# Pairwise bilinear recommender on eight cores: how six couples of embeddings are turned, how layer 2 is ordered, how weights are loaded

## The chip, the cores and the metric

The kernel runs on all 8 cores of one Trainium2 chip, 4 on each of its two dies. Every core computes 256 of the 2048 samples, with the same program and the same weights; the cores don't talk to each other. The time is device microseconds (us) of the slowest core. The median of 3 runs of the kernel before is 193.48 us (193.34 to 194.34).

## What is computed

```python
e = stack([tbl_f[ids[:, f]] for f in range(40)], axis=1)     # 2048 x 40 x 64, gathered
z = einsum('bie,fie,bif->bi', e[:, row], param, e[:, col])   # 780 pairs i < j, a 64 x 64 matrix each
h = concatenate([z, dense_ctx], axis=1)                      # 796
h = maximum(h @ W_top1 + b_top1, 0)                          # 512
h = maximum(h @ W_top2 + b_top2, 0)                          # 256
y = h @ W_top3                                               # 1
```

Everything is 32-bit floating point. One number of z is the bilinear form of two embeddings of a sample with that pair's own matrix.

## The kernel before

**Couples.** The 40 fields are taken two by two, 20 couples. A couple F of all 256 samples stands in `pT[:, F, :]`: 128 partitions (two fields of 64 numbers), 256 samples. Couples 0 to 3 come from small tables by one-hot matmuls on TensorE at the start. Couples 4 to 19 are gathered row by row: GpSimd issues four indirect DMAs a couple (`stage`, L278; two blocks of 128 samples, two fields), with spacing additions (`space`, L287) between them. A gathered block has its samples on the partitions, so it must be turned: TensorE transposes the two blocks into the PSUM tile `turn` (L455, `turn_couple`), ScalarE copies them to `pT` (L326, `take_couple`) and increments `p_ready`.

**Halves.** The 780 pairs are laid out as 100 halves of eight 64 x 64 forms each; two halves are a batch. For a half, TensorE multiplies weights with couples of `pT` into one of three PSUM slots `T` (L479, `bilinear`, four matmuls; each is two machine instructions in the profile), VectorE multiplies `T` with couples of `pT` into `prod` (L421), and TensorE sums `prod` over partitions into `z` (L493, `reduce`, four matmuls a batch). The order on TensorE is written out: the halves one after the other, behind every fourth half the `reduce` of two batches, so that four halves and two batches' sums follow each other as one period. `TURN_AFTER` says behind which half a couple is turned: for couples 11 to 19 three halves ahead of the first half that needs it, `FIRST_HALF` (couple 14: half 45; 15: 52; 16: 60; 17: 68; 18: 76; 19: 85).

**What waits for what.** `bilinear(h)` waits for `prod_ready` of half h-3 (its slot), for the weights, and, at a half that needs a new couple, for `p_ready`. VectorE waits for `T_ready`. `reduce(b)` waits for both of its halves' `prod_ready`; the two batches summed behind half h are those of halves h-5 to h-2. GpSimd's gathers wait for `turned` of five couples earlier.

**Weights.** SyncE loads `w`, a ring of ten batches, two batches in one DMA of 512 KB (`BATCHES_PER_LOAD`), asked for when five batches before have been multiplied; the first two loads don't wait. From batch 20 on the layer-1 weights (256 KB each) and then the rest of the tower's follow behind them on the same queue.

**Tower.** Layer 1 (`layer1`, L518) is summed on TensorE at the end, ScalarE makes `h1` (L368), layer 2 (L558) goes through the four blocks k of `h1` and, for each, the two blocks m of the sums; ScalarE makes `h2` (L372), and two matmuls give the output (L564).

Of the kernel before, what the change touches and what calls it, by code (L numbers as in the profile page):

```python
# [12 lines left out]
P = 128  # L13
FIELDS, E = 40, 64
COUPLES = FIELDS // 2
# [9 lines left out]
LOOKED_COUPLES = [0, 1, 2, 3]  # L25
# [2 lines left out]

ONEHOTS = 16
T_SLOTS, W_RING, PROD_RING = 3, 10, 4  # L30
BATCHES_PER_LOAD = 2

SHARED = 4
EAGER_LOADS, LOADED_AHEAD = 4, 5
# [4 lines left out]
AHEAD = 5  # L39
# [47 lines left out]
NEEDS = [max(max(m, j // 2) for tiles in units_of(h) for m, j in tiles) for h in range(HALVES)]  # L87
FIRST_HALF = [min(h for h in range(HALVES) if NEEDS[h] >= F) for F in range(COUPLES)]
OVER = COUPLES
TURN_AFTER = {}  # L90
for F in range(COUPLES):
    TURN_AFTER.setdefault(max(-1, FIRST_HALF[F] - 1 - (EARLY_LEAD if F < LATE_FROM else LEAD)), []).append(F)


def build(B, CTX, table_rows, H1, H2):
# [5 lines left out]
    BLOCKS = B // P  # L101
    M1, M2 = H1 // P, H2 // P
# [20 lines left out]
    with ctx:  # L123
        def sb(name, shape, dt=F32):
            return ctx.enter_context(nc.sbuf_tensor(name, shape, dt))
# [4 lines left out]
        def sem(name):  # L130
            return ctx.enter_context(nc.semaphore(name))
# [15 lines left out]
        onehot = sb("onehot", [P, ONEHOTS, 2 * B])  # L147
        stage = sb("stage", [P, len(GATHERED_COUPLES), BLOCKS, 2, E])
        pT = sb("pT", [P, COUPLES + 1, B])
        w = sb("w", [P, W_RING, WCOLS])  # L150
        prod = sb("prod", [P, PROD_RING, 2, 2, UNITS_PER_HALF, B])
        zs = sb("zs", [P, GROUPS, UNIT])
# [61 lines left out]
        gathered = [sem(f"gathered{i}") for i in range(len(GATHERED_COUPLES))]  # L214
        turned = sem("turned")
        p_ready = sem("p_ready")
        w_loaded = [sem(f"w_loaded{i}") for i in range(W_RING // BATCHES_PER_LOAD)]
        T_ready = sem("T_ready")
        prod_ready = sem("prod_ready")
# [3 lines left out]
        h1_ready = sem("h1_ready")  # L223
# [43 lines left out]
        @block.gpsimd  # L267
        def _(pool):
            pool.memset(space[:, 0, :], 0.0).then_inc(space_cleared, 1)
            pool.wait_ge(space_cleared, 1)  # L270
            pool.wait_ge(ids_loaded, 16)
            for n, F in enumerate(GATHERED_COUPLES):
                if n >= AHEAD:
                    pool.wait_ge(turned, n - AHEAD + 1)
                for c in range(BLOCKS):
                    for x in range(2):
                        f = 2 * F + x
                        pool.indirect_dma_start(  # L278
                            out=stage[:, n, c, x, :], out_offset=None, in_=tables[f][:, :],
                            in_offset=bass.IndirectOffsetOnAxis(ap=idx[:, c, ORDER[f]:ORDER[f] + 1], axis=0),  # L280
                        ).then_inc(gathered[n], 16)
                        k = 2 * BLOCKS * n + 2 * c + x
                        if k < UNSPACED:
                            continue
                        if k > UNSPACED:
                            pool.wait_ge(spaced, k - UNSPACED)  # L286
                        pool.tensor_tensor(space[:, 1, :], space[:, 0, :], space[:, 0, :], ALU.add  # L287
                                           ).then_inc(spaced, 1)

        @block.scalar  # L290
        def _(act):
# [28 lines left out]
            def take_couple(F):  # L320

                if F in LOOKED_COUPLES:
                    act.wait_ge(onehot_used, SLICES // SHARED * (LOOKED_COUPLES.index(F) + 1))
                else:
                    act.wait_ge(turned, GATHERED_COUPLES.index(F) + 1)
                act.copy(pT[:, F, :], turned_values(F)).then_inc(p_ready, 1)  # L326
                if F == COUPLES - 1:
                    act.copy(pT[0:E, OVER, :], turned_values(F)[E:P, :]).then_inc(p_ready, 1)

            def take_z(g):  # L330

# [24 lines left out]
            for h in range(-1, HALVES):  # L356
                for b in reduced_after(h):
                    if (b + 1) % SLOTS == 0:
                        take_z(b // SLOTS)
                for F in TURN_AFTER.get(h, ()):  # L360
                    if F not in LOOKED_COUPLES:
                        take_couple(F)
            take_z(GROUPS - 1)
            act.wait_ge(tower_loaded, 32)
            for m in range(M1):
# [12 lines left out]
        def _(dve):  # L378
# [37 lines left out]
            for h in range(HALVES):  # L416
                b, half = divmod(h, 2)
                dve.wait_ge(T_ready, h + 1)
                if half == 0 and b >= PROD_RING:
                    dve.wait_ge(reduced, b - PROD_RING + 1)  # L420
                dve.tensor_tensor(prod[:, b % PROD_RING, half, :, :, :],  # L421
                                  T_slot(h).rearrange("p (t v n) -> p t v n", t=2, v=UNITS_PER_HALF),
                                  couples_of(h), ALU.mult).then_inc(prod_ready, 1)

        @block.tensor
        def _(pe):
# [125 lines left out]
            layer1(FULL_GROUPS - 1, 1)  # L552
            layer1(FULL_GROUPS, 0)
            pe.wait_ge(tower_loaded, 32)
            for k in range(M1):
                pe.wait_ge(h1_ready, k + 1)
                for m in range(M2):
                    mm = pe.matmul(h2_sums[m], w2[:, k, P * m:P * (m + 1)], h1[:, k, :],  # L558
                                   start=(k == 0), stop=(k == M1 - 1))
                    if k == M1 - 1:  # L560
                        mm.then_inc(h2_summed, 1)
# [77 lines left out]
```

## Time and profile before

| | |
|---|---|
| median of 3 runs | 193.48 us |
| profiled execution, its own time | 193.47 us |
| its span on the slowest core (core 3) | 191.9 us |
| spans of the eight cores | 190.7 to 191.9 us |
| TensorE (PE) busy | 185.3 us, 97% |
| VectorE (DVE) busy | 130.8 us, 68% |
| GpSimd (POOL) busy | 94.9 us, 49% |
| ScalarE (ACT) busy | 27.2 us, 14% |
| TensorE's granted clock | 1.0 on seven cores, 0.999 on one |

PE is TensorE's matmuls, PEld its weight loads, SP is SyncE, which issues DMAs. "L455" is line 455 of the kernel. Matmuls are pipelined and their ends are modelled, so a busy TensorE isn't one at its peak. The chain of waits is followed back from the last instruction; "issue" in it is time in which nothing that the profile shows was waited for. Time idle on an engine that isn't the bottleneck costs nothing by itself.

### The profile page before, as it was taken

To read this page: it belongs to the slowest core of one execution; us is meant where nothing else is said; L and a number is where in the kernel's file an instruction comes from. 1 tells how busy PE (TensorE), PEld (TensorE's weight loads), DVE (VectorE), ACT (ScalarE), POOL (GpSimd) and SP (SyncE) were. 2 spreads that over 40 slices of the span, in tenths; PEclk is the share of its full clock that TensorE was granted. 3 is DMA by queue.
4 is the path that set the end of the run, shared out by engine and by line. 5 is a ranking of instruction groups with operands and counts; after the bars stand their busy time and mean duration, and the time that the engine had idled before them with its cause. 6 is when DMAs were issued, how large, how long until landed. Compare 5 with 4: busy or idle time off the path is not lost.

```text
span 191.9 us, 3962 instructions; the slowest of 8 cores (190.7 to 191.9 us)
## 1 busy us (share of the span) xinstructions
PE 185.3 (97%) x1470; PEld 115.9 (60%) x1470; DVE 130.8 (68%) x129; ACT 27.2 (14%) x56; POOL 94.9 (49%) x130
## 2 busy tenths in 40 slices
PE   6998999999997999999999999999999999999995
PEld 5466775566544655466555576555666555587682
DVE  2599286976677677977779877779877779850000
ACT  4869410000000001000000000100001000010032
POOL 2888888998888888988888800000000000000000
PEclk9999999999999999999999999999999999999999
DMA  5894156224441454668543223332033300000000
GB/s 79 234 285 153 21 162 204 66 87 133 130 119 35 130 180 138 187 230 268 160 132 86 75 103 113 109 108 77 37 111 113 109 0 3 0 0 3 0 0 0
DMA packets 8654, 20.05 MB, mean 105 GB/s; under 512 B 2239, under 2 KB 2384, under 8 KB 8636
## 3 DMA queue, kind: packets, MB, share of 16 engines
q1 hardware_dynamic: 6274, 17.56, 28.4%
q0 software_dynamic: 2048, 2.10, 6.0%
q8 instruction: 12, 0.20, 0.5%
q10 hardware_dynamic: 314, 0.14, 0.3%
q14 instruction: 6, 0.05, 0.1%
HBM read 19.80 MB, written 0.00 MB: 103 GB/s over the span
## 4 chain that ended last, share of the span: by engine, by line
PE 67%; POOL 24%; DMA 4%; issue 3%; ACT 0%; POOLq 0%; ACTq 0%
PE T L479 37%; PE z L493 18%; POOL stage L278 16%; POOL space L287 8%; PE T L518 7%; DMA stage<-tbl,idx 3%; PE turn L455 2%; PE T L558 2%; PE z L500 1%; DMA idx<-ids 1%; PE T L564 1%; PE z L505 0%; ACT h L372 0%; POOLq L286 0%; ACT y_sb L375 0%
## 5 line engine op out<-in xcount | busy, mean ns | idle before, releaser
L421 DVE TENSOR_TENSOR prod<-T,pT 128x1024 f32<-128x1024 f32 x100 | 115.9, 1218 | 35.5 <-PE T L479 29.7
L479 PE MATMUL T<-pT,w 64*128 64x256 f32 x800 | 97.5, 388 | 0.0
L479 PEld LDWEIGHTS T<-pT,w 64*128 64x128 f32 x800 | 74.2, 186 | 27.9 <-issue 21.8
L278 POOL DMA_INDIRECT stage<-tbl,idx x64 | 61.8, 965 | 12.9 <-POOL space L287 9.2
L493 PE MATMUL z<-prod,consts_sb 128*32 128x512 f32 x384 | 46.2, 598 | 0.0
L287 POOL TENSOR_TENSOR space<-space 128x200 f32<-128x200 f32 x61 | 32.7, 536 | 1.1
L493 PEld LDWEIGHTS z<-prod,consts_sb 128*32 128x32 f32 x384 | 10.0, 109 | 22.3 <-issue 22.3
L326 ACT COPY pT<-turn 128x256 f32<-128x256 f32 x16 | 6.0, 372 | 101.0 <-PE turn L455 83.1
L441 PE MATMUL T<-onehot,looked_tables 125*64 125x256 f32 x128 | 15.0, 382 | 1.4 <-ACT onehot L317 0.7
L389 DVE TENSOR_SCALAR onehot<-ids_everywhere,row_of_sb 125x512 f32<-125x512 f32 x24 | 13.5, 637 | 2.2 <-issue 2.2
L441 PEld LDWEIGHTS T<-onehot,looked_tables 125*64 125x64 f32 x128 | 10.4, 136 | 5.9 <-issue 3.6
L518 PE MATMUL T<-zs,w_sb 128*128 128x256 f32 x56 | 12.6, 383 | 0.0
L518 PEld LDWEIGHTS T<-zs,w_sb 128*128 128x128 f32 x56 | 10.5, 190 | 2.1 <-issue 0.7
L334 ACT COPY zs<-z 128x512 f32<-128x512 f32 (+1 forms) x4 | 2.1, 532 | 46.9 <-PE z L493 35.9
L455 PEld LDWEIGHTS turn<-consts_sb,stage 128*128 128x128 f32 x32 | 3.2, 140 | 9.0 <-issue 9.0
L455 PE MATMUL turn<-consts_sb,stage 128*128 128x128 f32 x32 | 7.0, 300 | 1.1 <-DMA stage<-tbl,idx 1.1
L528 PE MATMUL T<-zeros 128*128 128x256 f32 x12 | 4.9, 569 | 1.7 <-DVE zeros L406 1.7
L309 ACT ACTIVATE distance<-ids_everywhere,row_of_sb 125x512 f32<-125x512 f32 x8 | 5.4, 722 | 0.1
L317 ACT ACTIVATE onehot<-distance,ones 125x512 f32<-125x512 f32 x8 | 5.3, 712 | 0.0
L528 PEld LDWEIGHTS T<-zeros 128*128 128x128 f32 x12 | 3.2, 283 | 2.5 <-issue 1.9
L558 PE MATMUL T<-h,w_sb 128*128 128x256 f32 x16 | 3.7, 384 | 0.0
L558 PEld LDWEIGHTS T<-h,w_sb 128*128 128x128 f32 x16 | 3.0, 190 | 0.6 <-issue 0.2
(32 smaller groups left out, 19.0 us busy)
## 6 DMA issues: line engine op xcount, KB each, us to landing
w<-param SPq DMA_DIRECT2D x25, 512.0 KB
looked_tables<-tbl SPq DMA_DIRECT2D x8, 224.0 KB
w_sb<-w SPq DMA_DIRECT2D x7, 256.0 KB
stage<-tbl,idx POOLq DMA_INDIRECT x64
w_sb<-w SPq DMA_DIRECT2D x1, 512.0 KB
looked_tables<-tbl SPq DMA_DIRECT2D x8, 26.0 KB
consts_sb<-consts ACTq DMA_DIRECT2D x1, 111.0 KB
idx<-ids SPq DMA_DIRECT2D x1, 40.0 KB, 2.0
```

The costliest lines, as they stand in the source:

```text
L278: pool.indirect_dma_start(out=stage[:, n, c, x, :], out_offset=None, in_=tables[f][:, :], in_offset=bass.IndirectOffsetOnAxis(ap=idx[:, c, ...
L287: pool.tensor_tensor(space[:, 1, :], space[:, 0, :], space[:, 0, :], ALU.add).then_inc(spaced, 1)
L326: act.copy(pT[:, F, :], turned_values(F)).then_inc(p_ready, 1)
L389: dve.tensor_scalar(onehot[0:SLICE_ROWS, i % ONEHOTS, :], ids_everywhere[0:SLICE_ROWS, n, :], row_of[:, t:t + 1], None, ALU.is_equal).then ...
L421: dve.tensor_tensor(prod[:, b % PROD_RING, half, :, :, :], T_slot(h).rearrange("p (t v n) -> p t v n", t=2, v=UNITS_PER_HALF), couples_of( ...
L441: mm = pe.matmul(turned_values(F)[E * x:E * (x + 1), :], looked_tables[0:SLICE_ROWS, 2 * n + x, t, :], onehot[0:SLICE_ROWS, i % ONEHOTS, B ...
L455: mm = pe.transpose(turn[:, P * c:P * (c + 1)], stage[:, n, c, :, :].rearrange("p x e -> p (x e)"), ident)
L479: mm = pe.matmul(T_slot(h)[:, UNIT * t + B * v:UNIT * t + B * (v + 1)], w[rows, b % W_RING, cols], pT[rows, couple, :], start=True, stop=True)
L493: mm = pe.matmul(z[32 * v:32 * v + 32, :].rearrange("p (t n) -> p t n", t=2), sel(s), prod[:, b % PROD_RING, half, :, u, :], start=(s == 0 ...
L518: mm = pe.matmul(h1_sums[:, B * m:B * (m + 1)], w1[:, k, P * m:P * (m + 1)], zs[:, g, B * t:B * (t + 1)], start=(k == 0 and B * m % UNIT = ...
L528: pe.matmul(T_slot(1)[:, 0:B], zeros[:, 0:P], zeros[:, :], start=True, stop=True)
L558: mm = pe.matmul(h2_sums[m], w2[:, k, P * m:P * (m + 1)], h1[:, k, :], start=(k == 0), stop=(k == M1 - 1))
```

## The change

There are three edits.

1. Couples 14 to 19 aren't turned by TensorE. Behind its multiplication of half FIRST_HALF - 6, VectorE transposes the couple's `stage` by squares of 32 x 32 into a new tile `squares` (one instruction, 128 x 256). That leaves the 32 squares of the two blocks turned in themselves but in the wrong places. ScalarE puts them where they belong in `pT` with 16 copies, each of two squares (32 partitions, 2 x 32 elements), and increments `p_ready` with the last. Couple 19's second place, `OVER`, is then copied from `pT` and not from PSUM. `squares` has two buffers; from couple 16 on the transpose also waits for the copies of two couples earlier. GpSimd's wait for `turned` ends at the ten couples that TensorE still turns.
2. Layer 2 goes through the blocks of `h1` for the first block of its sums, and then again for the second.
3. `BATCHES_PER_LOAD` is 1: 50 loads of 256 KB, each with its own wait on SyncE and its own semaphore of ten, laid out batch by batch in memory. The first four loads don't wait.

```diff
-BATCHES_PER_LOAD = 2
+BATCHES_PER_LOAD = 1
...
+BLOCKS_FROM, BLOCKS_LEAD, SQUARE = 14, 5, 32
+BLOCKS_AFTER = {FIRST_HALF[F] - 1 - BLOCKS_LEAD: F for F in range(BLOCKS_FROM, COUPLES)}
 TURN_AFTER = {}
-for F in range(COUPLES):
+for F in range(BLOCKS_FROM):
...
+        squares = sb("squares", [P, 2, BLOCKS, P])
...
-                    pool.wait_ge(turned, n - AHEAD + 1)
+                    pool.wait_ge(turned, min(n - AHEAD + 1, BLOCKS_FROM - len(LOOKED_COUPLES)))
...
+            def place_squares(F):
+
+                act.wait_ge(squares_turned, F - BLOCKS_FROM + 1)
+                places = pT[:, F, :].rearrange("p (c r n) -> p c r n", c=BLOCKS, n=SQUARE)
+                for a in range(P // SQUARE):
+                    for r in range(P // SQUARE):
+                        placed = act.copy(places[SQUARE * a:SQUARE * (a + 1), :, r, :],
+                                          squares[SQUARE * r:SQUARE * (r + 1), F % 2, :,
+                                                  SQUARE * a:SQUARE * (a + 1)])
+                placed.then_inc(p_ready, 1)
                 if F == COUPLES - 1:
-                    act.copy(pT[0:E, OVER, :], turned_values(F)[E:P, :]).then_inc(p_ready, 1)
+                    act.wait_ge(p_ready, COUPLES)
+                    act.copy(pT[0:E, OVER, :], pT[E:P, F, :]).then_inc(p_ready, 1)
...
+                if h in BLOCKS_AFTER:
+                    place_squares(BLOCKS_AFTER[h])
...
+                if h in BLOCKS_AFTER:
+                    F = BLOCKS_AFTER[h]
+                    dve.wait_ge(gathered[GATHERED_COUPLES.index(F)], 16 * 2 * BLOCKS)
+                    if F - BLOCKS_FROM >= 2:
+
+                        dve.wait_ge(p_ready, F - 1)
+                    dve.transpose(squares[:, F % 2, :, :].rearrange("p c f -> p (c f)"),
+                                  stage[:, GATHERED_COUPLES.index(F), :, :, :].rearrange("p c x e -> p (c x e)")
+                                  ).then_inc(squares_turned, 1)
...
-            for k in range(M1):
-                pe.wait_ge(h1_ready, k + 1)
-                for m in range(M2):
+            for m in range(M2):
+                for k in range(M1):
+                    if m == 0:
+                        pe.wait_ge(h1_ready, k + 1)
```

On TensorE, between the z sums behind half 49 and half 52, the first half of couple 15, there stands before (a row is one matmul, or as many as its x says):

```order
L493 MATMUL z<-prod,consts_sb 32x512 [waits prod_ready]
L493 MATMUL z<-prod,consts_sb 32x512 x3
L455 MATMUL turn<-consts_sb,stage 128x128 [waits p_ready,gathered11]
L455 MATMUL turn<-consts_sb,stage 128x128
L479 MATMUL T<-pT,w 128x256 [waits prod_ready]
L479 MATMUL T<-pT,w 128x256 x3
L479 MATMUL T<-pT,w 128x256 [waits prod_ready]
L479 MATMUL T<-pT,w 128x256 x3
L479 MATMUL T<-pT,w 128x256 [waits w_loaded3,prod_ready,p_ready]
```

and now:

```order
L522 MATMUL z<-prod,consts_sb 32x512 [waits prod_ready]
L522 MATMUL z<-prod,consts_sb 32x512 x3
L508 MATMUL T<-pT,w 128x256 [waits w_loaded5,prod_ready]
L508 MATMUL T<-pT,w 128x256 x3
L508 MATMUL T<-pT,w 128x256 [waits prod_ready]
L508 MATMUL T<-pT,w 128x256 x3
L508 MATMUL T<-pT,w 128x256 [waits w_loaded6,prod_ready,p_ready]
```

The two turning matmuls are gone, the wait for `p_ready` stands where it stood, and every batch has a wait for its own weights.

On ScalarE, from couple 4's copy to the last of the z copies, there stands before:

```order
L326 COPY pT<-turn 128x256 x9
L334 COPY zs<-z 128x512
L326 COPY pT<-turn 128x256 x4
L334 COPY zs<-z 128x512
L326 COPY pT<-turn 128x256 x3
L328 COPY pT<-turn 64x256
```

and now:

```order
L332 COPY pT<-turn 128x256 x9
L352 COPY zs<-z 128x512
L332 COPY pT<-turn 128x256
L340 COPY pT<-squares 32x2x32 x64
L352 COPY zs<-z 128x512
L340 COPY pT<-squares 32x2x32 x32
L346 COPY pT<-pT 64x256
```

Six copies of a couple became 96 of two squares, and the z copy of the second group stands behind the copies of couple 17.

On VectorE, around the multiplication of half 46, there stands now (before, the same rows without the transpose):

```order
L441 TENSOR_TENSOR prod<-T,pT 128x1024 [waits T_ready]
L441 TENSOR_TENSOR prod<-T,pT 128x1024 [waits T_ready,reduced]
L450 STREAM_TRANSPOSE squares<-stage 128x256 [waits gathered11]
L441 TENSOR_TENSOR prod<-T,pT 128x1024 [waits T_ready]
L441 TENSOR_TENSOR prod<-T,pT 128x1024 [waits T_ready,reduced]
```

The transpose of couple 15 stands between the multiplications of halves 46 and 47.

## Rows read from the trace of the kernel before

**Rows 1.** The page: TensorE's busy us, share of the span, instructions.
```profile
PE 185.3 (97%) x1470; PEld 115.9 (60%) x1470; DVE 130.8 (68%) x129; ACT 27.2 (14%) x56; POOL 94.9 (49%) x130
```

**Rows 2.** Chain of waits in order of time: start us, us, what.
```profile
55.07 5.25 DMA stage<-tbl,idx
...
98.84 0.37 PE turn L455 x2
99.21 3.76 PE T L479 x32
102.97 1.85 PE z L493 x16
...
188.74 0.14 issue
```

**Rows 3.** Timeline, VectorE and TensorE: start us, us, engine, line, count [idle before].
```profile
94.48 4.62 DVE L421 TENSOR_TENSOR prod<-T,pT 128x1024 f32<-128x1024 f32 x4 [1.23 <-PE T L479]
...
99.14 3.83 PE L479 MATMUL T<-pT,w 64*128 64x256 f32 x32
...
100.46 4.62 DVE L421 TENSOR_TENSOR prod<-T,pT 128x1024 f32<-128x1024 f32 x4 [1.36 <-PE T L479]
...
106.07 4.62 DVE L421 TENSOR_TENSOR prod<-T,pT 128x1024 f32<-128x1024 f32 x4 [0.99 <-PE T L479]
```

**Rows 4.** Timeline, TensorE, core 3: the turn of couple 11.
```profile
60.45 0.41 PE L455 MATMUL turn<-consts_sb,stage 128*128 128x128 f32 x2 [1.14 <-DMA stage<-tbl,idx]
```

**Rows 5.** Timeline, TensorE, core 7: the turn of couple 11.
```profile
59.85 0.44 PE L455 MATMUL turn<-consts_sb,stage 128*128 128x128 f32 x2
```

**Rows 6.** Cores: span and mean granted clock.
```profile
core 3: 191.9 us, clock 1.000
...
core 7: 191.3 us, clock 1.000
```

**Rows 7.** Groups by line: shapes, count | busy us, mean ns | idle before, releasers.
```profile
L421 DVE TENSOR_TENSOR prod<-T,pT 128x1024 f32<-128x1024 f32 x100 | 115.9, 1218 | 35.5 <-PE T L479 29.7 <-issue 5.4
...
L287 POOL TENSOR_TENSOR space<-space 128x200 f32<-128x200 f32 x61 | 32.7, 536 | 1.1
...
L389 DVE TENSOR_SCALAR onehot<-ids_everywhere,row_of_sb 125x512 f32<-125x512 f32 x24 | 13.5, 637 | 2.2 <-issue 2.2
...
L406 DVE MEMSET zeros<- 128x256 f32 x1 | 0.3, 272 | 0.0
```

**Rows 8.** Tile stage: gathers, ns min/median/max, first and last start us.
```profile
L278 POOL DMA_INDIRECT stage<-tbl,idx x64: 940/958/1222, 3.9 to 108.3; - x64
```

**Rows 9.** Groups by line and shape, ScalarE.
```profile
L326 ACT COPY pT<-turn 128x256 f32<-128x256 f32 x16 | 6.0, 372 | 101.0 <-PE turn L455 83.1 <-issue 17.8
...
L334 ACT COPY zs<-z 128x512 f32<-128x512 f32 x3 | 1.8, 585 | 35.9 <-PE z L493 35.9
...
L340 ACT CAST ids_as_floats<-looked_ids_sb 1x512 fp32r<-1x512 int32 x2 | 1.2, 615 | 0.0
```

**Rows 10.** Timeline, ScalarE: two pairs of copies that follow each other.
```profile
9.20 0.56 ACT L298 COPY ids_everywhere<-T 125x512 f32<-125x512 f32 x1
9.66 0.58 ACT L298 COPY ids_everywhere<-z 125x512 f32<-125x512 f32 x1
...
146.71 0.37 ACT L326 COPY pT<-turn 128x256 f32<-128x256 f32 x1 [12.28 <-PE turn L455]
147.11 0.37 ACT L328 COPY pT<-turn 64x256 f32<-64x256 f32 x1
```

**Rows 11.** Timeline: the end of layer 2.
```profile
188.26 0.91 ACT L372 ACTIVATE h<-T,small_sb 128x256 f32<-128x256 f32 x2 [2.27 <-PE T L558]
...
189.28 0.11 PEld L564 LDWEIGHTS T<-h,small_sb 128*1 128x1 f32 x2 [0.32 <-issue]
```

**Rows 12.** Windows of 1 us: engines' busy us, PEclk, DMA share, GB/s.
```profile
56.00:57.00 1.00, 1.00 (x14) 0.51 (x8) 0.31 (x1) 0.00 (x0) 0.82 (x3) 1.00 0.94 311
...
71.00:72.00 1.00, 1.00 (x12) 0.89 (x12) 0.86 (x1) 0.28 (x1) 0.82 (x3) 1.00 0.98 369
```

More of the change, by code:

```diff
@@ L216, in build @@
         p_ready = sem("p_ready")
+        squares_turned = sem("squares_turned")
         w_loaded = [sem(f"w_loaded{i}") for i in range(W_RING // BATCHES_PER_LOAD)]
```

## The prediction

> **What bounds the kernel now.** I read the page's busy shares first: TensorE is busy 185.3 of 191.9 us [rows 1]. So a microsecond is won only where TensorE has less to do or waits less. The chain of waits, in order of time, then shows how its stretches follow: from 61 us on it is TensorE alone, four halves of the bilinear sums (32 machine instructions, 3.76 us), the sums over z of two batches (16 instructions, 1.85 us), and, where a couple is turned, 0.37 us of "turn" between them [rows 2]. A period is 3.76 + 1.85 = 5.61 us, and one half 0.94 us.
>
> The timeline shows VectorE beside it: four multiplications in 4.62 us, 1.155 us each, and 5.61 - 4.62 = 0.99 us of idle in a period without a turn [rows 3]. Before 61 us the chain runs over GpSimd's gathers instead: a gather of couple 11 issued at 55.07 lands 5.25 us later [rows 2], and TensorE, which wants to turn that couple, waits 1.14 us for it [rows 4]. Core 7 turns the same couple at 59.85 without a wait [rows 5]; its span is 191.3 us, that of core 3, the slowest, 191.9 [rows 6].
>
> All sums are made against the profiled execution, 193.47 us: 191.9 of span and 1.6 around it. The median of the runs is 193.48, so nothing is to be converted. A measurement of this kernel can tell about 0.5%, 1.0 us, from no change.
>
> **Part 1, six turns leave TensorE.** Couples 14 to 19 were turned by two matmuls each. Their 0.37 us lies on the chain each time [rows 2], and nothing of TensorE's takes their place: 6 x 0.37 = 2.22 us off. This holds only as long as what replaces the turn comes in time.
>
> **Part 2, the replacement.** It is a path of its own: VectorE's multiplication of half FIRST-6, VectorE's transpose behind it, 16 copies on ScalarE, the increment of p_ready, and TensorE's first half of that couple. How much room is there? Take couple 15. VectorE starts half 46 at 94.48 and is done after 1.22 us, at 95.70 (the mean of one is 1218 ns) [rows 3, 7]. TensorE starts half 52, the third of the burst that begins at 99.14, at 99.14 + 2 x 0.94 = 101.02 [rows 3]. The turn of 0.37 us in between is gone, so the room is 101.02 - 0.37 - 95.70 = 4.95 us. All six couples have the same distance of six halves.
>
> The transpose takes 256 elements of each of 128 partitions, from SBUF to SBUF, and the trace has no transpose. Bounds: 0.27 us, the memset of the same shape, which only writes, and 1.22 us, the multiplication of 1024 elements, four times as many [rows 7]. The line through the operation from SBUF over 512 elements (0.637 us) and that multiplication, 1.13 ns an element, gives 0.637 - 256 x 0.00113 = 0.35 us for 256; I take 0.40, as the bound above is the far one. On VectorE itself it lies in the 0.99 us of idle: the last of the four multiplications ends at 105.08 + 0.40 = 105.48, and the next burst's first starts at 106.07 [rows 3]. Four of the six transposes stand behind a burst's first multiplication and delay its second, on which the later of the two z sums waits; that one starts 0.93 us into the z stretch of 102.97, at 103.9, and the second multiplication would end at 100.46 + 2.31 + 0.4 = 103.2 [rows 2, 3]. Price on VectorE: 0, as long as a transpose stays under about 0.9 us. The transpose also waits for its gather, with the multiplications queued behind it. The 64 gathers run from 3.9 to 108.3 us, 1.66 us apart [rows 8]; couple 14's last, the 44th, is issued at 75, with the longest landing above it is there by 81, and VectorE comes to it at about 85: 0.
>
> A copy moves 64 elements per partition, 32 partitions to 32 others, SBUF to SBUF. Copies from PSUM take 0.372 us for 256 elements and 0.585 for 512, 0.83 ns an element; the cast from SBUF takes 0.615 for 512 [rows 9]. So 0.615 - 448 x 0.00083 = 0.242 us for 64. Do neighbours overlap? The copy at 9.66 starts 0.10 us before the one at 9.20 has ended; both stand on the same partitions. The copy at 147.11, which reads and writes from other partitions than the one before, starts 0.03 us after its end [rows 10]. Nearly every one of the 16 changes its partitions, so I take no overlap: 16 x 0.242 + 15 x 0.025 = 4.25 us. Bounds: with the overlap, 16 x 0.15 = 2.4 us; at the price of the whole 256-element copy, 16 x 0.40 = 6.4 us. For a handover from one engine to the next I take the 0.14 us between ScalarE's h2 and TensorE behind it [rows 2], twice.
>
> The Trainium skill speaks against this part: "VectorE: DVE Perf Modes", section on the TRN2 errata, says that an instruction of ScalarE or VectorE with its source in SBUF pays a fixed extra cost, so that many small tiles pay it each time, and advises 512 elements or more. By its ScalarE row (224 cycles plus the elements, at 1.2 GHz) a copy of 64 would be 0.240 us, an estimate, and 16 with the same gaps 4.2 us; the cast of 512 would be 0.613, and the trace has 0.615 [rows 9]. By it the sum below stays as it is.
>
> The path then takes 0.40 + 0.14 + 4.25 + 0.14 = 4.93 us against 4.95 of room. It arrives on time with nothing to spare. The small terms may err by 0.1 us either way, and only lateness counts, so I put 0.05 us on each couple, 0.3 us in all. It is paid once per couple and not carried on, as seven to nine halves lie between two couples.
>
> **Part 3, weights one batch at a time.** The same bytes come in 50 transfers of 256 KB, not 25 of 512. A partition's row is 2 KB now, as in the layer-1 weights, which are issued from 68 us on: from 71 to 72 us, where they run, the DMA engines move 369 GB/s at a share of 0.98, against 311 at 0.94 from 56 to 57, where weights in 4 KB rows run [rows 12]. So the smaller row is not dearer. Every second batch is requested two halves later than before, still ten halves (14 us) ahead of its use, so the added waits of TensorE are satisfied when it comes to them: 0. What may be won is the gather: the weights that run from 56 us on, ahead of couple 11's last gather, are half as many, and the other half is requested only when half 23 is done, about 58. I expect the wait of 1.14 us to go. The slowest core is then one like core 7, which didn't wait: 191.9 - 191.3 = 0.6 us off the time [rows 6]. Bounds: 0, if the landing is late for another reason, and 1.0 us lost, if the second half meets it.
>
> **Part 4, layer 2's order.** The sums of m = 0 end 1.8 us sooner, but the output needs h2 of m = 1 as well, whose matmuls end when they did. ScalarE's two activations took 0.91 us from 188.26, and the second product's weights were loaded at 189.28, 0.11 us behind them [rows 11]. Only the first product moves ahead, and the second still starts at 189.3. I take 0; bounds 0.1 either way.
>
> **The sum.** 193.47 - 2.22 + 0.3 - 0.6 - 0 = 190.95, rounded to 191.0 us.
>
> **Rivals.** (a) The gather wait stays: 193.47 - 2.22 + 0.3 = 191.6 us. For it: the landing took 5.25 us, more than the weights ahead of it explain. (b) The copies are dear, and the kernel is slower. The place is TensorE's wait for p_ready at six first halves; the price is 16 times what a copy with its gap costs above 0.267 us, six times. The 2.8 us won elsewhere are eaten where a couple is late by 0.47 us, at (4.95 - 0.68 + 0.47) / 16 = 0.296 us a copy; at 0.33 us the path takes 5.96, 1.0 us too long, 6 us in all: 193.47 - 2.82 + 6.0 = 196.7 us. For it: the trace has no copy of so few elements. Against: the part per element comes from two lengths of the same copy. (c) The transpose costs as much as a multiplication, 1.2 us: the path is 0.8 us longer, 4.7 us in all, and the time is 195.4 us. (d) The transpose waits for GpSimd. The three transposes before 109 us run beside GpSimd's spacing additions of 0.54 us [rows 7, 8]; a wait for one of them makes three couples late by 0.5 us: 191.0 + 1.5 = 192.5 us. Against it: of the 35.5 us that VectorE's multiplications waited, 29.7 are put down to TensorE and none to GpSimd [rows 7]. The Trainium skill, "SBUF — State Buffer", section "SBUF: two separate sides", has a port pair that VectorE and GpSimd share, as an exclusive lock for some VectorE operations from SBUF; no row here shows it.
>
> **Chances.** The sum as it stands, 190.2 to 191.5: 0.50. (a): 0.16. (d): 0.05, half of it faster. (b) at 0.28 to 0.30 us a copy, which ends within 0.5% of before: 0.10; dearer: 0.14. (c): 0.05. So faster by over 0.5% (under 192.5) 0.68, within 0.5% 0.13, slower 0.19. For 8 in 10 the range may leave out the dear ends of (b) and (c) and no more; it runs from 190.2, both gains in full and no lateness, to 194.2.
>
> **What would show it.** Right: 20 instructions of "turn" and not 32, ScalarE's new copies near 0.24 us and 4.2 us from first to last, no idle of TensorE before the first halves of couples 14 to 19, no wait at couple 11, layer 2's end unchanged. Wrong: TensorE idle behind ScalarE's p_ready at six places, or VectorE's idle per period gone.

## The result, and the profile after

The median of the changed kernel is 191.18 us (190.49 to 191.49, 4 runs), that of the kernel before beside it 193.68 us (193.34 to 194.34, 4 runs). The ratio is 0.9862 with an interval of 0.9821 to 0.9902, so 1.9 to 3.5 us faster. A second comparison further down gives 0.9866 (0.9812 to 0.9919). The profiled execution took 190.97 us; 191.0 was predicted. The ratios leave disturbed runs out, so they need not be the quotients of the medians.

The page of the kernel after, busy shares, and the issues of the weights. The rows answer to [rows 1]: TensorE has 12 instructions and 0.8 us of work less, ScalarE 90 instructions and 21.6 us more.

```profile
PE 184.5 (98%) x1458; PEld 114.3 (60%) x1458; DVE 132.9 (70%) x135; ACT 48.8 (26%) x146; POOL 94.6 (50%) x130
...
w<-param SPq DMA_DIRECT2D x50, 256.0 KB, 2.8
```

The 0.8 us is less than six turns because the two pages show different cores, and the core shown after had slower matmuls at its start (below): from the first bilinear half on core 5 is busy 2.14 us less than core 3 before, and ahead of it 1.35 us longer.

The chain of waits of the kernel after, in order of time (start us, us, what), on its slowest core, core 5:

```profile
1.08 3.60 DMA looked_ids_sb<-looked_ids
7.06 2.00 PE T L557 x4
9.07 15.09 PE T L470 x128
24.15 1.95 PE T L508 x16
...
92.40 3.76 PE T L508 x32
96.16 1.85 PE z L522 x16
98.01 3.75 PE T L508 x32
...
182.38 3.56 PE T L588 x16
...
186.03 0.48 ACT h L392
...
```

Against [rows 2], two things are gone: the 0.37 us of "turn" between a z stretch and the next four halves, and the gather in the middle (55.07 before). From 7 us on the chain is TensorE, but for about a microsecond of ScalarE at the end. What sits at its head now counts: the first bilinear half starts at 24.15 here.

The timeline of the kernel after, core 5, around couple 15 (start us, us, engine, line, count [idle before]):

```profile
93.65 1.23 DVE L441 TENSOR_TENSOR prod<-T,pT 128x1024 f32<-128x1024 f32 x1 [1.10 <-PE T L508]
...
94.79 0.43 DVE L450 STREAM_TRANSPOSE squares<-stage 128x256 f32<-128x256 f32 x1
...
95.15 3.45 DVE L441 TENSOR_TENSOR prod<-T,pT 128x1024 f32<-128x1024 f32 x3
95.31 4.05 ACT L340 COPY pT<-squares 32x64 f32<-32x64 f32 x16 [6.14 <-DVE squares L450]
...
97.94 2.86 PE L508 MATMUL T<-pT,w 64*128 64x256 f32 x24
```

This is the new path. VectorE's transpose starts before the multiplication ahead of it has ended (93.65 + 1.23 = 94.88). ScalarE's 16 copies run from 95.31 to 99.36. TensorE's burst from 97.94 goes through them without an idle stretch; the half that needs couple 15 starts at 99.77 in the trace.

The groups by line of the kernel after (count | busy us, mean ns | idle before, releasers), to be held against [rows 7, 9]:

```profile
L441 DVE TENSOR_TENSOR prod<-T,pT 128x1024 f32<-128x1024 f32 x100 | 116.0, 1215 | 29.7 <-PE T L508 29.5
...
L508 PE MATMUL T<-pT,w 64*128 64x256 f32 x800 | 97.4, 388 | 0.0
...
L340 ACT COPY pT<-squares 32x64 f32<-32x64 f32 x96 | 23.2, 242 | 42.9 <-DVE squares L450 41.8
...
L484 PE MATMUL turn<-consts_sb,stage 128*128 128x128 f32 x20 | 4.4, 301 | 0.0
...
L450 DVE STREAM_TRANSPOSE squares<-stage 128x256 f32<-128x256 f32 x6 | 2.6, 434 | 0.0
```

The row to read first is L508: TensorE's idle time ahead of its 800 sums is 0.0, so no half waited for a couple. The copies' mean is 242 ns, the number in the prediction.

**A measure that leaves the start out.** The eight cores begin their first half between 21.7 and 24.1 us, and not the same cores in each run. So I subtract: from the first matmul of the bilinear sums to the end of the core's span. Before, this is 167.25 to 167.32 us on the three cores without a gather wait, and up to 170.0 on those with one. After, it is 165.06 to 165.15 on five cores, and 165.4 to 165.5 on three that waited 0.2 to 0.3 us for a gather. Between cores without waits the difference is 2.2 us; from here on such ranges are those of the cores that didn't wait for a gather. The slowest core's account then closes: before 23.4 + 168.5 = 191.9 (core 3, with its wait of 1.14 [rows 4]), after 24.1 + 165.1 = 189.2: turns -2.2, the wait -1.2, a later start +0.7, together -2.7 us of span.

### The profile page after: what moved, and what is told of

Its sections match the earlier page's. It is cut to its first block, busy times and chain, and to the rows that moved or that the text cites. A ratio compares the mean times of both kernels' runs of the same rounds, so it can differ in the third digit from the quotient of the medians.

```text
span 189.2 us, 4106 instructions; the slowest of 8 cores (187.0 to 189.2 us)
## 1 busy us (share of the span) xinstructions
PE 184.5 (98%) x1458; PEld 114.3 (60%) x1458; DVE 132.9 (70%) x135; ACT 48.8 (26%) x146; POOL 94.6 (50%) x130
## 4 chain that ended last, share of the span: by engine, by line
PE 95%; DMA 2%; ACT 1%; issue 0%; ACTq 0%
PE T L508 50%; PE z L522 24%; PE T L470 8%; PE T L547 7%; PE turn L484 2%; DMA looked_ids_sb<-looked_ids 2%; PE T L588 2%; PE T L557 1%; PE z L529 1%; ACT ids_as_floats L358 1%; PE T L564 0%; PE T L594 0%; PE z L534 0%; ACT h L392 0%; ACT y_sb L395 0%
## 5 line engine op out<-in xcount | busy, mean ns | idle before, releaser
L508 PE MATMUL T<-pT,w 64*128 64x256 f32 x800 | 97.4, 388 | 0.0
L508 PEld LDWEIGHTS T<-pT,w 64*128 64x128 f32 x800 | 74.3, 186 | 30.8 <-issue 24.8
L340 ACT COPY pT<-squares 32x64 f32<-32x64 f32 x96 | 23.2, 242 | 42.9 <-DVE squares L450 41.8
L332 ACT COPY pT<-turn 128x256 f32<-128x256 f32 x10 | 3.7, 372 | 45.4 <-PE turn L484 45.4
L470 PEld LDWEIGHTS T<-onehot,looked_tables 125*64 125x64 f32 x128 | 9.4, 146 | 5.9 <-issue 1.6
L557 PE MATMUL T<-zeros 128*128 128x256 f32 x12 | 5.8, 656 | 1.8 <-DVE zeros L426 1.8
L557 PEld LDWEIGHTS T<-zeros 128*128 128x128 f32 x12 | 3.7, 326 | 2.9 <-issue 2.2
L484 PE MATMUL turn<-consts_sb,stage 128*128 128x128 f32 x20 | 4.4, 301 | 0.0
L484 PEld LDWEIGHTS turn<-consts_sb,stage 128*128 128x128 f32 x20 | 2.0, 140 | 3.8 <-issue 3.8
```

The source lines that it names most:

```text
L340: placed = act.copy(places[SQUARE * a:SQUARE * (a + 1), :, r, :], squares[SQUARE * r:SQUARE * (r + 1), F % 2, :, SQUARE * a:SQUARE * (a + 1)])
L470: mm = pe.matmul(turned_values(F)[E * x:E * (x + 1), :], looked_tables[0:SLICE_ROWS, 2 * n + x, t, :], onehot[0:SLICE_ROWS, i % ONEHOTS, B ...
L484: mm = pe.transpose(turn[:, P * c:P * (c + 1)], stage[:, n, c, :, :].rearrange("p x e -> p (x e)"), ident)
L508: mm = pe.matmul(T_slot(h)[:, UNIT * t + B * v:UNIT * t + B * (v + 1)], w[rows, b % W_RING, cols], pT[rows, couple, :], start=True, stop=True)
L557: pe.matmul(T_slot(1)[:, 0:B], zeros[:, 0:P], zeros[:, :], start=True, stop=True)
```

## The experiments

### The turns alone, put back

e2 keeps the small loads and layer 2's order, but turns couples 14 to 19 on TensorE again.

```diff
-BLOCKS_FROM, BLOCKS_LEAD, SQUARE = 14, 5, 32
+BLOCKS_FROM, BLOCKS_LEAD, SQUARE = COUPLES, 5, 32
...
-                    pool.wait_ge(turned, min(n - AHEAD + 1, BLOCKS_FROM - len(LOOKED_COUPLES)))
+                    pool.wait_ge(turned, n - AHEAD + 1)
...
+                if F == COUPLES - 1:
+                    act.copy(pT[0:E, OVER, :], turned_values(F)[E:P, :]).then_inc(p_ready, 1)
```

> The changed kernel with all sixteen gathered couples turned by TensorE again; the loads and layer 2's order stay as changed. Theory (each of the six turns lay on TensorE's chain at 0.37 us, and nothing took its place): 191.2 + 2.2 = 193.4 us, 0.37 us of turn six times in the chain. Rival (part of the gain comes from elsewhere, VectorE's or ScalarE's new work being paid for): 192.5 us or less.

Timeline of TensorE, e2, core 0:

```profile
95.79 1.92 PE L524 MATMUL z<-prod,consts_sb 128*32 128x512 f32 x16
97.64 0.44 PE L486 MATMUL turn<-consts_sb,stage 128*128 128x128 f32 x2
98.01 3.83 PE L510 MATMUL T<-pT,w 64*128 64x256 f32 x32
```

The turn stands between the z sums and the next halves again, 98.01 - 97.64 = 0.37 us. The ratio to before is 0.9985 (0.9952 to 1.0017), the median 192.78 us where 193.4 was expected, and from first half to end the cores take 167.25 to 167.33 us: the six turns are worth 2.2 us, 0.37 each, with nothing lost to what replaces them.

### The path's reserve, taken away

e4 lets VectorE's transpose come one half later, five halves ahead of the couple's use and not six.

```diff
-BLOCKS_FROM, BLOCKS_LEAD, SQUARE = 14, 5, 32
+BLOCKS_FROM, BLOCKS_LEAD, SQUARE = 14, 4, 32
```

> The changed kernel with VectorE's transpose one half later, five halves ahead of the couple's first half and not six. The path through VectorE and ScalarE then starts one multiplication, 1.155 us, later. In the changed kernel it arrives 0.41 us before TensorE's first matmul for four couples and 0.24 for two; with 0.14 us of handover the spare time is 0.27 and 0.10. Theory (lateness is paid in full, once per couple): 4 x 0.89 + 2 x 1.05 = 5.7 us, 196.9 us, and TensorE idle before six first halves. Rival (TensorE makes it up in the next period): under 193 us.

Waits of TensorE, e4, core 1 (us in total, times, longest):

```profile
PE T L508 <- ACT pT L340: 4.7, 6, 1.0
```

Timelines of ScalarE and TensorE, e4, core 0:

```profile
96.50 4.05 ACT L340 COPY pT<-squares 32x64 f32<-32x64 f32 x16 [7.18 <-DVE squares L450]
...
97.99 2.00 PE L508 MATMUL T<-pT,w 64*128 64x256 f32 x16
100.69 2.00 PE L508 MATMUL T<-pT,w 64*128 64x256 f32 x16 [0.70 <-ACT pT L340]
```

TensorE now waits for the copies at each of the six couples: 0.70 us at four, 0.96 or 0.97 at couples 14 and 19. From first half to end it takes 170.6 us, 5.5 more than the changed kernel, and the ratio to before is 1.0188 (1.0143 to 1.0233), 197.1 us of 193.5, where 196.9 was expected. So lateness isn't made up later; it is paid once per couple and nearly in full (5.5 of the 5.7 us worked out beforehand), which is the mechanism of rival (b). Of the 5.5 us the rows show 4.7 as idle; the ends of matmuls are modelled, and where the rest stands isn't resolved.

The run also gives the price of a handover. The last copy ends in the trace at 100.54, TensorE goes on at 100.69: 0.144 us, within 2 ns on every couple and core. With that, the changed kernel's spare can be read. Its copies end 0.41 us before TensorE's half at couples 15 to 18, and 0.24 at 14 and 19, so 0.27 and 0.10 us were left. Divided by 16 copies, the path at couples 14 and 19 breaks at 6 ns more a copy.

### The copies in another order

e7 exchanges the two loops around the copies, so that neighbours share the partitions that they read and change those that they write; in the changed kernel it is the other way round.

```diff
-                for a in range(P // SQUARE):
-                    for r in range(P // SQUARE):
+                for r in range(P // SQUARE):
+                    for a in range(P // SQUARE):
```

> The changed kernel with the loops of the 16 copies exchanged: four copies in a row read the same partitions and write others. Theory 1 (a change of the partitions that are read keeps a copy from starting before the one ahead has ended): 12 of 16 copies start 0.1 us before the end of the one ahead, 0.15 us apart, 4 stay 0.254 apart, and the first copy's start to the last one's end is 2.7 us, not 4.05. Theory 2 (a change of either side does it): 4.05 us. The time stays at 191.2 us in both, since the path isn't late.

Timeline of ScalarE, e7, core 6:

```profile
94.89 4.05 ACT L340 COPY pT<-squares 32x64 f32<-32x64 f32 x16 [6.15 <-DVE squares L450]
```

On the core shown sixteen copies take 4.05 us in both orders, so each starts 254 ns after the one before, 12 ns behind its end. From first half to end: 165.06 to 165.13 us, as in the changed kernel; the time of its one run is 190.44 us. Neither side alone decides whether copies overlap. Neighbours that share both sides weren't tried.

### One and two couples more

e5 hands over couple 13 as well, e6 couples 12 and 13.

```diff
-BLOCKS_FROM, BLOCKS_LEAD, SQUARE = 14, 5, 32
+BLOCKS_FROM, BLOCKS_LEAD, SQUARE = 13, 5, 32    # e5; 12 in e6
```

> The changed kernel with couple 13 turned by VectorE and ScalarE too, seven couples in all. Its gather lands at about 71 us and VectorE comes to it at about 74; its path has more than 5 us of room. Theory (each turn taken from TensorE is worth 0.37 us as long as its path is in time): from the first half to the end 165.1 - 0.37 = 164.75 us on a core without waits, and the time 0.4 us under the changed kernel. Rival (the earlier couples run into the gathers): VectorE waits for the gather, TensorE idle, 165.1 us or more.

> The changed kernel with couples 12 and 13 turned by VectorE and ScalarE too, eight couples in all. The gather of couple 12 lands at 63.5 to 64.7 us and VectorE comes to it at about 66. Theory: from the first half to the end 165.1 - 0.74 = 164.4 us without waits, and the time 0.7 us under the changed kernel, 190.4 us. Rival (the gather lands after VectorE has come to it on some cores, and the multiplications behind it wait): 165 us or more there.

Timelines of VectorE and TensorE, e5, core 1:

```profile
104.17 1.22 DVE L441 TENSOR_TENSOR prod<-T,pT 128x1024 f32<-128x1024 f32 x1 [1.35 <-PE T L508]
105.31 0.43 DVE L450 STREAM_TRANSPOSE squares<-stage 128x256 f32<-128x256 f32 x1
105.67 1.18 DVE L441 TENSOR_TENSOR prod<-T,pT 128x1024 f32<-128x1024 f32 x1
...
102.49 2.86 PE L508 MATMUL T<-pT,w 64*128 64x256 f32 x24
105.54 0.70 PE L508 MATMUL T<-pT,w 64*128 64x256 f32 x4 [0.19 <-DVE prod L441]
```

Groups by line, e6:

```profile
L484 PE MATMUL turn<-consts_sb,stage 128*128 128x128 f32 x16 | 3.5, 300 | 0.0
```

e5 takes 164.92 to 165.03 us from first half to end (median 190.14 us, ratio 0.9841, 0.9793 to 0.9889), only 0.1 to 0.2 less than the changed kernel where one turn should give 0.37. Its trace shows one new idle stretch: at 105.54 TensorE waits 0.19 us for VectorE's product that ran from 104.17. That product stands ahead of the transpose, so the transpose didn't push it back. It started 0.54 us behind the end of its half's matmuls (103.63), where the same product of the kernel after starts 0.19 us behind (104.87 and 104.68); what held VectorE for the other 0.35 us isn't shown, and I leave it open. It isn't a semaphore that came late: the product's last wait ended at 103.77, and it starts 0.40 us behind that. The same product, that of half 54, starts 0.40 us behind its last wait on all eight cores, which come to it at times up to 1.7 us apart, and no other product of this run or of the kernel after starts more than 0.2 us behind its own. That speaks for a place in VectorE's program and against something that another engine does. e6 has no such wait and takes 164.21 to 164.32, 0.85 less for two turns (0.74); the other 0.1 us isn't explained. It is the best kernel of this study: 189.77 us (189.21 to 190.95), ratio 0.982 (0.9776 to 0.9865), which overlaps with that of the changed kernel.

### The loads alone, added and taken back

e8 is the kernel before with the small loads only. e10 and e1 are the changed kernel with two batches a load again. e9 is the changed kernel once more, on the same chip as e8 and e10.

```diff
-BATCHES_PER_LOAD = 2
+BATCHES_PER_LOAD = 1     # e8; the reverse in e1 and e10
```

> The changed kernel with two batches per weight load again. Theory (the half-size transfers ahead of couple 11's last gather are what brought its landing forward): the landing of couple 11 goes back from 55.5 to 57.9 us after the span's start (changed kernel, all cores) to 58 to 60, TensorE waits up to 1.5 us for it again on several cores, and the time is 0.3 to 0.6 us above the changed kernel's 191.2: 191.5 to 191.8 us. Rival (the wait went because of chance in the start, the load size does nothing): landings stay under 58, no wait over 0.3 us on any core, 191.2 us.

> The kernel before with one part of the change alone: the weights come one batch per transfer; six late turns stay on TensorE and layer 2 keeps its order. Theory (the prediction's part 3): couple 11's last gather lands 1 to 2 us earlier than before, no core waits for it, from the first bilinear half to the end every core takes 167.25 to 167.35 us as the kernel before does on cores that don't wait, and the slowest core, and with it the time, gains 0.6 us: 0.997 of before. Rival (the slowest core is the one whose first half starts last, and its gathers are in time anyway): the waits go, but the time gains 0 to 0.2 us, 0.999 to 1.000 of before. Second rival (more transfers cost TensorE waits for weights elsewhere): over 167.4 us from first half to end and a ratio over 1.000.

> The changed kernel as it is, beside the two others of this call on the same chip, so that the worth of the loads is read from two pairs: before against loads alone, and two per load against this one. Theory: 0.986 of before, 165.05 to 165.5 us from the first bilinear half to the end. If the loads are worth 0.6 us, two per load stands 0.003 above this ratio; if the rival holds, 0 to 0.001 above it.

> The changed kernel with two batches per transfer again, as the kernel before has them; the turns on VectorE and ScalarE and layer 2's new order stay. Theory: cores whose first half starts early wait 0.7 to 2.2 us for the gathers of couples 9 and 11, cores that start late don't; the time is 0.6 us above that of the changed kernel in this call, a ratio 0.003 higher. Rival (the late starters set the time): 0 to 0.2 us above it, a ratio at most 0.001 higher.

TensorE at couple 11, timeline, e10, core 0, and a couple earlier, couple 9, e1, core 7:

```profile
58.89 0.41 PE L484 MATMUL turn<-consts_sb,stage 128*128 128x128 f32 x2 [1.01 <-DMA stage<-tbl,idx]
```

```profile
47.81 0.41 PE L484 MATMUL turn<-consts_sb,stage 128*128 128x128 f32 x2 [2.19 <-DMA stage<-tbl,idx]
```

The same place in e8, core 0, which has the small loads:

```profile
59.62 0.44 PE L455 MATMUL turn<-consts_sb,stage 128*128 128x128 f32 x2
```

These two cores 0 don't come to the gather at the same time: e8's starts its first half at 23.75 us, e10's at 21.8. On core 7 of e8, which starts at 21.5, TensorE comes to couple 11 at 57.46 and waits 0.24 us, against 57.88 and 1.01 on core 0 of e10.

| | couple 11's last gather lands | longest waits for gathers | ratio to before | worth of the loads |
|---|---|---|---|---|
| before | 58.3 to 60.3 us | 1.8 us | | |
| e8, loads alone | 57.1 to 58.0 | 0.35 | 0.9953 (0.9921 to 0.9985) | 0.9 us (0.3 to 1.5) |
| e2, loads and layer 2 | 57.1 to 57.9 | 0.32 | 0.9985 (0.9952 to 1.0017) | 0.3 us (-0.3 to 0.9) |
| after; e9 | 55.5 to 57.9; 57.2 to 58.3 | 0.34; 0.72 | 0.9862; 0.9866 | |
| e1, two a load | 58.1 to 59.3 | 2.2 | 0.9893 (0.9866 to 0.9921) | 0.6 us, against after |
| e10, two a load | 58.0 to 60.2 | 1.8 | 0.9882 (0.9831 to 0.9932) | 0.3 us, against e9 |

The effect is shown in both directions: with small loads the gathers of couple 11 land 1 to 2 us sooner and the waits shrink, on every kernel that has them; with large ones both come back. That it comes from fewer weights ahead of the gather is argued and not shown by itself. The small loads cost nothing elsewhere: the cores of e8 that don't wait for a gather take 167.26 to 167.35 us from first half to end, as before. In time it is worth something between 0.3 and 0.9 us. Only e8's interval excludes zero by itself; the 0.6 us of e1 is the difference of two comparisons, each with a kernel before of its own. The waits stand on cores whose first half starts early (core 0 of e10 at 21.8 us); the cores that start after 23.2 don't wait in e1 and e10, because they come to the gathers later. So part of the waits was hidden behind the late starters, which is what the rival said, but not all: with large loads the turns bring 2.1 us (e1, 0.0107 of 193.5) and 2.3 (e10, 0.0118 of 193.7), with small ones 2.6 to 2.7.

The slowest core in each of the two profiles with large loads lost more than its wait. On core 7 of e1 the z sums behind couple 9's turn took 3.37 us, the next ones 1.93; the second fence is the granted clock of that core, in tenths, in 40 equal slices of the span:

```profile
49.41 3.37 PE L522 MATMUL z<-prod,consts_sb 128*32 128x512 f32 x16
...
56.93 1.93 PE L522 MATMUL z<-prod,consts_sb 128*32 128x512 f32 x16
```

```profile
PEclk9999999999699999999999999999999999999999
```

The trace's clock records give 0.50 from 49.0 to 52.4 us, behind the wait of 2.19 us; on core 4 of e10 they give 0.50 from 48.9 to 52.3, behind a wait of 1.77. From first half to end these cores take 3.9 and 3.4 us more than one without a wait, about 1.7 us beyond the wait itself. Core 2 of e10 waited 1.51 us and kept 1.00, so not every wait is followed by the fall, and that the wait causes it is likely but not shown.

### Layer 2 in its old order

```diff
-            for m in range(M2):
-                for k in range(M1):
-                    if m == 0:
-                        pe.wait_ge(h1_ready, k + 1)
+            for k in range(M1):
+                pe.wait_ge(h1_ready, k + 1)
+                for m in range(M2):
```

> The changed kernel with layer 2 in the old order, blocks of h1 outside and blocks of its sums inside. Theory (the output needs the second block's sums, which end at the same time in either order): from layer 2's first matmul to the end of the output copy 5.45 us, as in both kernels, and 191.2 us within 0.1. Rival (the new order saves the first output product, 0.4 us): 191.6 us.

Timeline of TensorE's end, e3, core 3:

```profile
182.89 3.69 PE L587 MATMUL T<-h,w_sb 128*128 128x256 f32 x16
186.86 1.02 PE L593 MATMUL T<-h,small_sb 128*1 128x256 f32 x4 [0.28 <-ACT h L392]
```

The same of the kernel after, core 5:

```profile
182.24 3.69 PE L588 MATMUL T<-h,w_sb 128*128 128x256 f32 x16
185.86 0.59 PE L594 MATMUL T<-h,small_sb 128*1 128x256 f32 x2
186.64 0.59 PE L594 MATMUL T<-h,small_sb 128*1 128x256 f32 x2 [0.19 <-ACT h L392]
```

The order splits the output's four instructions in two pairs, and the last pair starts 4.40 us after layer 2's first matmul in the new order; in the old one all four end 186.86 + 1.02 - 182.89 = 4.99 us after it, in the new one 186.64 + 0.59 - 182.24 = 4.99. It is worth nothing: e3 takes 165.05 to 165.12 us from first half to end, and its ratio is 0.989 (0.9833 to 0.9946).

### The start

Since the slowest core is now simply the one that starts its first half last, I tried to make all start early. In e9 the cores differ already at the products of zeros that stand between the ids and the one-hot sums. Timeline of TensorE, e9, core 5 and then core 0:

```profile
6.04 1.13 PE L557 MATMUL T<-zeros 128*128 128x256 f32 x4
7.63 14.06 PE L470 MATMUL T<-onehot,looked_tables 125*64 125x256 f32 x128 [0.46 <-DVE onehot L409]
```

```profile
6.35 2.07 PE L557 MATMUL T<-zeros 128*128 128x256 f32 x4
8.36 15.46 PE L470 MATMUL T<-onehot,looked_tables 125*64 125x256 f32 x128
```

The same four instructions take 1.13 us on one core and 2.07 on the other, while the granted clock of both stretches reads 1.00. On core 0 that isn't a measurement: a view counts a stretch without a clock record as 1.00, and core 0's records begin at 11.3 us, core 5's at 5.8. My theory was that a longer run of zeros ahead of the ids would bring all cores to the faster pace. e11 puts ten there instead of eight; e12 does so on top of e6.

```diff
-WARM_UP, STAY_WARM = 4, 2
+WARM_UP, STAY_WARM = 5, 2
```

> The changed kernel with ten products of zeros ahead of the ids in place of eight; nothing else. In the runs so far the first bilinear half starts at 21.6 to 22.1 us on some cores and at 23.0 to 24.1 on others; on the late ones the four products of zeros behind the ids took 2.07 us, on the early ones 1.13, and TensorE had ended the first eight at 5.50 and stood until 5.62. Theory (what separates them is whether TensorE has come to its faster pace by then; a longer run of zeros brings all cores to it): all eight cores take 1.13 us there, every first half starts at 21.8 to 22.3, the cores then lose 0.3 to 0.7 us to the gathers of couples 9 and 11, and the time is 189.0 to 189.8, about 1.8 us below the changed kernel. Rival (the late start comes from the transfers of the ids and tables, not from TensorE's pace): the zeros only delay the ids by 0.4 to 0.9 us and the time is 191.6 to 192.1.

> The same filled start with couples 12 to 19 turned by VectorE and ScalarE, the best version so far (189.77 us). Theory: 164.2 us from first half to end plus 0.3 to 0.7 for the gathers of couples 9 and 11, first halves at 21.8 to 22.3, so 188.2 to 188.9 us. Rival: the late starts stay and are 0.4 to 0.9 us later, 190.2 to 190.7 us.

Timeline of TensorE, e11, core 0 and then core 1:

```profile
7.00 2.07 PE L557 MATMUL T<-zeros 128*128 128x256 f32 x4
...
23.90 2.00 PE L508 MATMUL T<-pT,w 64*128 64x256 f32 x16
```

```profile
6.39 1.13 PE L557 MATMUL T<-zeros 128*128 128x256 f32 x4
...
18.81 5.83 PE L470 MATMUL T<-onehot,looked_tables 125*64 125x256 f32 x52 [0.56 <-ACT onehot L323]
24.57 1.78 PE L508 MATMUL T<-pT,w 64*128 64x256 f32 x14
```

The remedy failed. Four of the eight cores still show about 2.07 us, only later, and core 1 starts its first half at 24.57 although its zeros ran fast: it waits for ScalarE's one-hots. e11 came to 191.58 us (ratio 0.9885, 0.9858 to 0.9913) and e12 to 190.80 (0.9865, 0.9831 to 0.9900), about the rival's numbers. So there are at least two causes of a late start. The first can be read from the traces: TensorE's pace, as the theory had it. Windows of the kernel after, core 5 (its zeros took 2.08 us) and then core 7 (1.13); TensorE's busy time and matmuls stand behind the comma:

```profile
8.00:10.00 2.00, 2.00 (x9) 0.96 (x9) 2.00 (x4) 2.00 (x4) 1.82 (x3) 1.00 1.00 266
...
12.00:14.00 2.00, 2.00 (x22) 1.30 (x20) 2.00 (x5) 1.87 (x4) 1.83 (x3) 1.00 0.97 261
```

```profile
8.00:10.00 2.00, 2.00 (x22) 1.57 (x20) 1.89 (x5) 2.00 (x5) 1.82 (x3) 1.00 1.04 256
```

Core 5 does 9 products in 2 us, later 22, and core 7 does 22 from the beginning; core 5's clock records begin at 11.3 us, so the 1.00 in its first row stands for no record. It is so in all fourteen profiles: where a core has records, they begin at 9.8 to 14.1 us if its zeros took about 2.07 us, and at 4.6 to 7.1 if they took about 1.13. The slow pace is that of half the clock: core 2 of e8, whose records give 0.50 from 8.0 to 11.4 us, does 8 of these products from 8.29 to 10.00, and then 22 in 2 us. So the cores with slow zeros begin at the lower of TensorE's two clock levels, 1.2 GHz, and the changed kernel's slowest core is one of them. Why some cores leave it sooner isn't shown. The second cause, waits as on core 1 of e11, wasn't settled. The Trainium skill, "TensorE: Matmul & The Clock Gate", section "Part 1: The HAM clock gate", says that the number of matmuls at the lower pace differs between runs of the same kernel; the traces agree in that the slow core isn't the same in each run.

## Why the prediction held, point by point

**The turns (-2.22).** Right: 2.2 us, by the cores without waits before and after, and by e2.

**The replacement's price (+0.3).** This term of the sum was mis-sized: it is 0. Measured from the end of the multiplication, the path is 0.35 (the transpose takes 0.434, more than the 0.40 taken, but starts 0.085 before the multiplication ends), 0.09 to ScalarE (0.14 was taken), 4.05 for the copies (their 242 ns was exact, their gaps 12 ns and not 25), 0.144 to TensorE: 4.63 in all, where 4.93 was predicted. The room was mis-read too. The prediction gave all six couples the same 4.95 us because all are six halves ahead; it is 4.89 at couples 15 to 18 but 4.73 at 14 and 19, where the transpose and the half stand at other places of their bursts. The outcome of 0 is thus narrower than the forecast's single number suggests: 0.27 and 0.10 us of spare. The trace agrees with the Trainium skill here: 0.242 us a copy against 0.240, an estimate by the ScalarE row of "VectorE: DVE Perf Modes", section on the TRN2 errata. The fixed part that it warns of was in the price, and ScalarE, 26% busy, had the time for it.

**The rivals.** (b) and (c) are refused by the rows L340 and L450, 242 and 434 ns; that the price of lateness was told rightly is shown by e4. (d) didn't come: the transpose's idle time is 0.0, and its six instances lie between 433 and 435 ns beside GpSimd's additions and without them. (a) is refused in its mechanism, since the landing did come forward and the slowest core had no wait.

**The loads (-0.6).** The mechanism held: the landing moved and the wait of the slowest core went. The step "the slowest core is then one like core 7" leaves out what made core 7 take 191.3 us. Without waits every core takes the same 167.3 us from first half to end; core 7 is long because it starts its first half at 24.0, 0.6 us later than core 3. Nor did its late start spare it the wait: its last gather of couple 11 had landed at 58.34, before TensorE came to it on core 3 (59.31), while core 3's landed at 60.32. With the waits gone, whichever core starts last is the slowest, and a wait on an early core was partly free. The term's size, 0.6 us, lies between the four readings (0.3, 0.3, 0.6, 0.9) and can't be fixed better with these runs.

**VectorE's room.** Right for the six couples: the row L508 has no idle time, so no half of TensorE waited for a product. With a seventh couple there was one such wait of 0.19 us (e5), with eight none (e6), so it doesn't come from VectorE's load.

**Layer 2 (0).** Right, to 0.01 us.

The total of 191.0 us agrees with the measured 190.97 and 191.18, partly by luck, because errors cancelled. The missing +0.3 of lateness is offset by 0.1 us less for the loads (the wait gave 1.2, but the slowest core started its sums 0.7 later) and by 0.16 more around the span (1.75 us against 1.59).

## What to carry to other kernels

When the bound engine's work is moved to engines with time to spare, work the new path out instruction by instruction against the room of each user separately, since users at the same distance in steps needn't have the same distance in time; here 0.10 us decided, and one step of the loop later the kernel was slower than before. On eight cores, compare from a common event (here the first half) to the end, or the difference of the cores' starts hides or fakes gains of under a microsecond. A wait on a core that isn't the last one is worth only what it sticks out over the late starters. And before a clock of 1.00 is trusted, see whether the trace has a record for that stretch: the pace of equal matmuls told what the reading hid.

## What the runs showed of the hardware that wasn't expected

- ScalarE's 32 x 64 copies from SBUF to SBUF start 254 ns apart at 242 ns each, in either order of the loops. The pair at 9.20 and 9.66 us that overlapped by 0.10 us [rows 10] moves 125 x 512 from PSUM. What allows that overlap was not found.
- VectorE's transpose of 128 x 256 took 434 ns, within 2 ns in all six, and started 0.08 us before the multiplication ahead of it had ended.
- TensorE resumes 0.144 us after ScalarE's last copy, the same within 2 ns on every core and couple of e4.
- The same matmuls ran at 0.28 or 0.52 us each at the start of different cores (1.13 / 4 and 2.07 / 4). The slow cores keep about half the pace until their clock records begin, at 9.8 to 14.1 us, and a longer run of work ahead of them didn't make them all fast.
- Behind waits for gathers of 2.19 and 1.77 us at 48 us the granted clock fell to 0.50, and the two cores lost about 1.7 us more each; behind a wait of 1.51 it stayed at 1.00.
- Loads of half the size were not dearer: TensorE never waited for weights, and gathers issued among them landed 1 to 2 us sooner.
